# A two-layer decoder: products that nobody reads ahead of TensorE steps, a reordered set of first loads, and another merged order

### What is the reference?

```python
x = ln(x + attn(x))                    # 16 heads of 8, causal, fp32
x = ln(x + einsum("bsei,bse->bsi", proj_out[e] @ relu(proj_in[e] @ x), gate))
                                       # 8 experts, all of them for each row (256 hidden);
                                       # gate[b,s,e] = sum over k of ctx[b,k,s] * (tok[b,k,s] == e)
x = ln(x + moe_top2(x, W1, W2))        # 8 experts, 2 of them for each row, 128 hidden
x = ln(x + causal_mean(x))
x = ln(x + cross_attn(x, ctx, ctx))    # one head; keys and values from ctx
x = ln(x + moe_top2_softmax(x))        # 8 experts, 2 of them for each row, 512 hidden
```

### Which lines change?

Ten products run on a cleared tile before the first constants have landed. Ahead of 35 TensorE steps stand 1 to 9 products of a 128x128 bf16 tile with a 128x512 bf16 tile, 125 in all, written into the bank that the step is about to overwrite; they wait for that bank and for nothing else. The sync engine issues the loads for groups 3 to 7, the zeroing and the later weights only behind the context of group 1. ScalarE waits for the pack of small constants (small_in) where it first reads it. The merged order is another one.

```diff
+IDLE = (   # 673 digits, one for each PE step in its order; 35 of them not zero, sum 125
+    "000000600300000200000120030052050320000501400000000000000000000000000000000000000000000000000000000000000000"
...
+)
 MERGED = (   # the merged order of all steps on all engines; about the same multiset of signs, permuted
-    "334634343C4C5ACCB4AA6(BBA4C%46*C3B6BC4A46(ABBA)B3C4CAB3BCA4CAABBBACC3BBCACA3B6(B46BA(CCABBCACA53BB43BA4CAC%B",
+    "334634343C4C5ACCB4AA6(B4%CB6*4AC3B6BC4A46(ABAB6B3)C4CAB3BCA4CAABBB3CC3B4C334A4CBABA6B(BACCABBCACA5BBBA(ACC%B",
...
             for k in range(PIECES):
                 sp.dma_start(w_raw[:, k], ...).then_inc(w_raw_in[k], 16)
-            sp.dma_start(x_all[:, 1], x_tiles[:, 1]).then_inc(x_in[1], 16)
+            for g in (1, 2):
+                sp.dma_start(x_all[:, g], x_tiles[:, g]).then_inc(x_in[g], 16)
             sp.dma_start(w_out[2], t["w_out2"]).then_inc(w_out_in[2], 16)
-            for g in range(2, GROUPS):
-                sp.dma_start(x_all[:, g], x_tiles[:, g]).then_inc(x_in[g], 16)
-            load_late(0)
-            sp.wait_ge(cleared, 1)
-            ... (zeroing of rows_sorted, owners, w_out[3], b_out: the same lines as below)
+            def load_rest():
+                for g in range(3, GROUPS):
+                    sp.dma_start(x_all[:, g], x_tiles[:, g]).then_inc(x_in[g], 16)
+                load_late(0)
+                sp.wait_ge(cleared, 1)
+                for p in range(len(PARTS)):
+                    sp.dma_start(rows_sorted[p].rearrange("(k n) d -> k n d", k=P),
+                                 rows[3][:, 0, 0:1].to_broadcast([P, BLOCKS[p], D])).then_inc(zeroed, 16)
+                sp.dma_start(owners, t["no_owner"]).then_inc(zeroed, 16)
+                sp.dma_start(w_out[3], t["w_out3"]).then_inc(w_out_in[3], 16)
+                for st in (3, 6):
+                    sp.dma_start(b_out[st][:]..., t[f"b_out{st}"]...).then_inc(b_out_in, 16)
...
                 if kind == "ctx_in" and g + 1 < GROUPS:      # sync engine, in step order
                     sp.wait_ge(light_full[bank_of[u]], turn[u] + 1)
                     load_ctx(g + 1)
+                    if g == 0:
+                        load_rest()
...
             act.wait_ge(act_set_up, 4)                        # scalar engine, before its first step
-            act.wait_ge(small_in, 16)
...
                     if g == 0:                                # its ctx_kv step
                         act.wait_ge(cleared, 3)
+                        act.wait_ge(small_in, 16)
...
                     full(u)                                   # its x_q step
+                    act.wait_ge(small_in, 16)
...
         def _(pe):
+            pe.wait_ge(cleared, 1)
+            for _ in range(10):
+                pe.matmul(mix[:, 1, 0:P], rows[3][:, 0, 0], rows[3][:, 0, 1], start=True, stop=True)
             pe.wait_ge(consts_in, 16)
...
                 taken[bank_of[u]] = u                         # take(u): the bank is free
+                if u == order.light[step]:
+                    idle_products(step, light[:, bank_of[u]])
                 return light[:, bank_of[u]]
...
+            def idle_products(step, bank):
+                for _ in range(idle_before.get(step, 0)):
+                    pe.matmul(bank, identb, causal, start=True, stop=True)
+
+            idle_before = {step: int(n) for step, n in zip(order.on["P"], IDLE)}
...
                     q = js[0] // 4                            # the s_up step
+                    if n >= 2:
+                        pe.wait_ge(hid_done[n % 2], n // 2)
+                    idle_products(step, hid[:, n % 2])
                     if js[0] % 4 == 0:
                         read_out(("rows_turn", p, st, q))
-                    if n >= 2:
-                        pe.wait_ge(hid_done[n % 2], n // 2)
```

More of the change, by code:

```diff
@@ L208 @@
 SIGNS = "ABCDEFGHIJKLMNOPQRSTUVWXYZabcdefghijklmnopqrstuvwxyz0123456789!#$%&()*+,-./:;<=>?@"
-MERGED = (
-    "334634343C4C5ACCB4AA6(BBA4C%46*C3B6BC4A46(ABBA)B3C4CAB3BCA4CAABBBACC3BBCACA3B6(B46BA(CCABBCACA53BB43BA4CAC%B",
[L212 to L230, removed]
@@ new lines @@
+IDLE = (
+    "000000600300000200000120030052050320000501400000000000000000000000000000000000000000000000000000000000000000"
+    "000000000000000000000000000000000000000000000000000000000000000000000000000000000000000000000000000000000000"
+    "000000000000000000000000000000000000000000000000000000000000000000000000000000000000000006510401000210000000"
+    "000000000000000000000000000000000000000000000000000000000000000000000000000000000000928509050000000000000000"
+    "000000000000000000000000000000000000000000000000000000000000000000000000000000000000000000000000000000000020"
+    "142201000000000000000000000000000000000000000000000000000000000000000000000000000920000000000000000000000000"
+    "0000000000000000000000000"
+)
@@ new lines @@
+MERGED = (
+    "334634343C4C5ACCB4AA6(B4%CB6*4AC3B6BC4A46(ABAB6B3)C4CAB3BCA4CAABBB3CC3B4C334A4CBABA6B(BACCABBCACA5BBBA(ACC%B",
+    "BC*A(8C)A!BBA!BA9C!BBAC9ACC89B!BFBGAFCG3CBFC(FGFH(AHABFCGABFBBAHFCGFCBCFHGA%CBF*(BA)HABAB5FCGAFCBCBAAC8HBB3B",
+    "!F4!GA9A!FC96FCBCB839C34!ABABH4FHBAMGACFLGMFCBCBALFCAGHAB(BFBKHFLCGKF(BMFHG3CFC%HA*FBCGA(AB)FB5BAHACFGCFCBB3",
+    "C84HB3!F4!GAA9B!AB6A9CFCB8CBF9!ACAFHBBHABGMAFLCGFMBC3LCFBCA4KF(BBALG(AHBACFGCFCBBFCGAH3BHABKB5FMAFCGAC%BCF*B",
+    "CA8HBBA(H)3BF!4!G3A94!FC9ACB3CBF4C8GAHFB9FHB!AH6FBMGA(LFGFM(LCFGHKABCFBCLACKAMBFBBAHGKCFMBAFBGAFCNxCxFxxGCxA",
+    "x3HxBxB3HFB45AHAFCGFCNBCBFHG8C3!BA!4ABA9B!A9CFCBFNCBC8A9A!B3BHBAH4FMG%FC*LGMFCL6CFBHTGKTA(FLC)BFHBGFAHKBPMAQ",
+    "TPBAQAxCFxxGC3xCBFBC3P46HABA(QFBTBAG5PCAQFCxBBCFxxxGC8HBF!(AHAB!3B%4P(*9P)!AQR9PCTPTQPC8QxRF9xBT!AxGCAxPTBCP",
+    "QPRAQxBxAxBxBPTCTPQCFBxCxAxRPxBAQ3CTTP4HPQPRFBxQTAxBHxPB(PQPAQR3CTPPQCABRPBF(TRGAMTFGCFLC%XF*(BBHAGMAB5FLCAF",
+    "CBBCFGCFcHBG8HWFFHGWAFB!VFWHV)F!GUH9UFYWbGKFLWFVbKAaW!VHVHBU9MVMUXVAbLXUMaCVCZLCUBbKLW8K9bVABCaA!ABBMUBFVGbK",
+    "UMaFGFWNxZFadxGWxZxxZVHxFaxWx(VFAaHGUFCVUCBNZWAaFBGCAAVWBZBWFBFbGAWaNCVZBaWAHVZHFBCUFWWG8VHFWc!VUbFYTVTGU!UV",
+    "FbXVHPaUQb9PTV!PQUHFQxWaxPxHxPVTMZQUPRVxaUxLTWZxQx9PTWPQPR8VxQWx9PxbVxPTTPQU!MFQxRVxaUxGbTPTWxLPPQReFVxgQTFG",
+    "xTxPxPQWhPRKxQFxLHxGTKPMPQPFRQTPHPQFRhGTPFRTFHGFFHGFFHcGFFHGFFHH22M22h2L2M22LJbKLKbaMbKMaXZZndbnxbxxaxxbxaxx",
+    "aZZNaaZWajkZnjWjkbVj2kWjlV2jjlckUNkj2WWja2kZlajnVZkWjbV2UjYbjkja2lljVnbkUlca2UjVZTjTajlVZkUbk2PVnjQUaTkbPWPQ",
+    "2jXjQxlVTPxkxPbxQP2UnjQxRVjxxUbkxTPTaW2PQPxbQxWaxPxlVZRQPWTPTRVjxxjbTQxUbkPPQl2ZRPdajVbTjQUlaPWPakZQnRZaPcTj",
+    "RajTVkWZljna2ZkjbX2jlajkZlj2aZkbj2jbkjnaljkbjla2jcnjlkZaj2WkZj2bjkj2kleanljgjkj2jkjlh2ljWnkj2VljWkjbV2bkUjWj",
+    "Wkj2VlUlkjYWnhjlV2bjjalkbkj2jVl2kUajUVZjbVjbkhUa2ljVnbjklUa2jWlkVj2UlnVUZadXZrWannZWaZVWajVZbkUVjnaUkjWcZ2kj",
+    "rjV2laWjkqj2jkljqZ2knjpbjkjl2bjkjal2ljnkbjla2jqjkZk2qajnqpjjlkrslZnkj2bjp2jkljla2bjkjle2kgjnjkj2jklhjnl2jkqj",
+    "2jkjq2klpjnlqjksjlnkj2jlp2jqkhjlp2jjlksk2jnjkjl2jknjl2jkjhl2jkjl2kjjkjlnj2kjl2jkjl2jkhjl2kjjkjl2jnkjl2jklj2l",
+    "nnnirjkjnjkkj2jl2jkjl2jkmjl2kmjnjrqkj2jkljl2qjkjlp2jkjl2kjnjkjlm2jkmj2jmkqjm2kqm2lpljmqjrsklpjnjkjl2jkjl2jkj",
+    "l2jkjlkjmjkmjljmkqjmjkqmjqpmkmslljpmjqkmlpjjmksjlmjkmjljmkljmlmssqqpqqqppsqps",
@@ L594, in _ @@
                              ).then_inc(w_raw_in[k], 16)
-            sp.dma_start(x_all[:, 1], x_tiles[:, 1]).then_inc(x_in[1], 16)
+            for g in (1, 2):
+                sp.dma_start(x_all[:, g], x_tiles[:, g]).then_inc(x_in[g], 16)
             sp.dma_start(w_out[2], t["w_out2"]).then_inc(w_out_in[2], 16)
-            for g in range(2, GROUPS):
-                sp.dma_start(x_all[:, g], x_tiles[:, g]).then_inc(x_in[g], 16)
-            load_late(0)
-            sp.wait_ge(cleared, 1)
[L601 to L610, removed]
+            def load_rest():
[9 more added lines that the diff above has]
+                for st in (3, 6):
+                    sp.dma_start(b_out[st][:].rearrange("p (e c) -> p e c", e=E),
+                                 t[f"b_out{st}"].rearrange("e p c -> p e c")).then_inc(b_out_in, 16)
             def evicted(step):
```

### What did one profiled run look like?

One profiled execution on the slowest core, in us unless ns is written; L12 is line 12 of the kernel. 1 busy time (PEld: TensorE's weight loads), 2 busy tenths in 40 slices (PEclk: granted clock), 3 DMA queues, 4 the chain that ended last, 5 costly groups with the idle time before them and its releaser, 6 DMA issues.

```text
span 793.4 us, 18112 instructions
## 1 busy us (share of the span) xinstructions
PE 679.6 (86%) x5872; PEld 588.9 (74%) x5872; DVE 526.4 (66%) x2063; ACT 477.9 (60%) x1231; POOL 401.8 (51%) x449
## 2 busy tenths in 40 slices
PE   4857999999999999996899895597997799969870
PEld 3525888888888898884688895387986698869770
DVE  3757878979889886999988845547467266312334
ACT  3635567665656667465776842496766776735562
POOL 2826005152038776436772077771167665777760
PEclk9878999999999999998999998699999999998895
DMA  9930000000002236200213535676564567856522
GB/s 292 306 89 14 2 1 15 2 15 1 2 14 57 65 108 155 65 27 8 74 54 85 160 115 197 196 204 197 142 196 135 155 195 202 242 167 204 165 82 83
DMA packets 113386, 89.01 MB, mean 112 GB/s; under 512 B 21776, under 2 KB 96912, under 8 KB 113024
## 3 DMA queue, kind: packets, MB, share of 16 engines
q1 hardware_dynamic: 103936, 69.10, 30.7%
q0 software_dynamic: 8928, 17.38, 7.2%
q10 hardware_dynamic: 432, 1.39, 0.5%
HBM read 60.51 MB, written 27.52 MB: 111 GB/s over the span
## 4 chain that ended last, share of the span: by engine, by line
PE 57%; POOL 12%; DVE 12%; issue 8%; ACT 5%; DMA 5%; DVEq 0%; SPq 0%; ACTq 0%; POOLq 0%
PE mix L1352 12%; POOL rows_back L748 6%; PE mix L1397 6%; PE hid L1376 5%; POOL rows_sorted L733 4%; PE hid L1334 4%; PE light L1304 3%; PE hid L1335 3%; PE hid L1336 3%; PE light L1292 3%; PE light L1283 3%; DMA rows_back<-rows_done,slot 2%; PE light L1232 2%; PE light L1314 2%; ACT x_all L869 2%
## 5 line engine op out<-in xcount | busy, mean ns | idle before, releaser
L733 POOL DMA_INDIRECT rows_sorted<-x_all,slot x128 | 124.9, 976 | 68.9 <-issue 37.7
L748 POOL DMA_INDIRECT rows_back<-rows_done,slot x112 | 107.6, 961 | 58.6 <-issue 37.4
L903 ACT ACTIVATE hidden_s<-hid,early 128x128 f32<-128x128 f32 x340 | 96.6, 368 | 50.2 <-PE hid L1376 49.5
L1352 PE MATMUL mix<-late 128*128 128x128 f32 x1024 | 125.3, 276 | 0.0
L1352 PEld LDWEIGHTS mix<-late 128*128 128x128 f32 x1024 | 120.7, 192 | 5.7 <-issue 3.8
L1094 DVE TENSOR_TENSOR rows_y<-mix,b_out 128x128 f32<-128x128 f32 x170 | 43.2, 287 | 117.9 <-PE mix L1397 106.3
L889 ACT ACTIVATE late<-hid 128x512 f32<-128x512 f32 x128 | 75.0, 596 | 58.3 <-PE hid L1336 52.5
L1397 PE MATMUL mix<-late,hidden_s 128*128 x680 | 94.4, 283 | 10.1 <-DVE rows_y L1094 7.2
L1376 PE MATMUL hid<-rowsT,early 128*128 128x128 f32 x680 | 95.1, 285 | 8.4 <-ACT rowsT L909 8.4
L1397 PEld LDWEIGHTS mix<-late,hidden_s 128*128 128x128 f32 x680 | 85.8, 198 | 14.4 <-issue 14.1
L1376 PEld LDWEIGHTS hid<-rowsT,early 128*128 128x128 f32 x680 | 85.9, 199 | 12.6 <-ACT rowsT L909 12.4
(11 more groups left out here) (154 smaller groups left out, 1377.9 us busy)
## 6 DMA issues: line engine op xcount, KB each, us to landing
early<-in_w_in SPq DMA_DIRECT2D x85, 258.0 KB, 3.1
rows<-rows_sorted SPq DMA_DIRECT2D x38, 256.0 KB, 3.2
rows_done<-rows_y SPq DMA_DIRECT2D x33, 256.0 KB, 2.6
staged<-in_w_in SPq DMA_DIRECT2D x85, 64.5 KB, 2.0
rows_sorted<-rows SPq DMA_DIRECT2D x2, 1984.0 KB, 12.6
x_all<-in_x SPq DMA_DIRECT2D x8, 256.0 KB, 7.7
rows_sorted<-x_all,slot POOLq DMA_INDIRECT x128
late<-in_w_out SPq DMA_DIRECT2D x1, 2048.0 KB, 11.3
```

The lines of the kernel that those rows point to most:

```text
L733: pool.indirect_dma_start(out=rows_sorted[p], out_offset=bass.IndirectOffsetOnAxis(slot[p, st][:, TILES * k + i, c:c + 1], 0), in_=x_all[: ...
L748: pool.indirect_dma_start(out=rows_back[n % 2][:, c, i], out_offset=None, in_=rows_done[p], in_offset=bass.IndirectOffsetOnAxis(slot[p, st ...
L903: ins = act.activation(hidden_s[st][:, k % 2, j * P:(j + 1) * P], hid[:, n % 2, j * P:(j + 1) * P], ACT.Relu, bias=staged[st][:, r, place[ ...
L1352: ins = pe.matmul(mix[:, m % 2, i * D:(i + 1) * D], hidden[:, k % 2, c, i * P:(i + 1) * P], w_out[2][:, e, c], start=(c == 0), stop=(c == ...
```

### How fast was the old version?

| | |
|---|---|
| time, median of 3 runs | 797.01 us (795.02 to 797.21) |
| the profiled execution | 795.16 us, span 793.4 us |
| TensorE (PE) products busy | 679.6 us, 86% |
| VectorE (DVE), ScalarE (ACT), GpSimd (POOL) busy | 66%, 60%, 51% |
| mean granted clock of TensorE | 0.944 |

### Did it help?

Change in run time: -2.6%.

The kernel takes 774.72 us (median of 4 runs, 773.5 to 781.27) against 797.11 us (795.02 to 797.67); the ratio is 0.9744, 95% interval 0.9695 to 0.9793, which is 20 us less of 797 by the ratio and 22 us by the medians. The profiled execution was the slowest of the new kernel's runs, 781.27 us with a span of 779.2 us, so its span is only 14.2 us shorter than that of before; at the last scatter of rows, near 673 us, it leads by 17.4 us.

The account below looks back on a forecast made before the run. Bounds: the attention chain waiting for loads in the first 60 us, and later TensorE gaps. Start 12, later gaps 3, order 1: 797 - 12 - 3 - 1 = 781 us, put at 783 for waits taking some back; range 774 to 791.

Parts of the forecast that it names:

- the context load: Second group's context load, issued at 40 us behind bulk loads, landing at 46.9 us: issued earlier, about 6 us go.
- the later products: TensorE's later gaps: 360 to 380 us and those near the end may give 1 us each; 3 us in all.
- the clock at the start: TensorE at about half clock after early gaps: ten products ahead give 1.7 us, the work after 45 us 2 us.
- the order: New merged order of steps, whole kernel: 1 us gained, with several us of doubt either way.
- The copy that waited for a pack of constants it does not read: ScalarE's copy of xT_in at 9.20 us waited for the ffn_pack load; without that wait about 2.4 us go.
- the first four 512-column passes: Start of kernel: four fp32 products took 3.75 us against 1.02 us for two later; ten products ahead can give 1.7 us.
- the second dip: TensorE's clock at 0.56 at 45 to 50 us; the half-clock work after 45 us was priced at 2 us.
- GpSimd sets the chain from 480 to 520 us: At 480 to 520 us GpSimd's row transfers set the chain, one after another, so warming TensorE buys little.
- the "slower" story of the forecast: Half of 125 products run past their operands' arrival, new order loses 8 us in row stages: about 803 us; slower 0.03.
- The deduction of 1 to 2 us for waits that take something back: Whole kernel: other waits take back some of the start's gain, so 783 us was said instead of 781 us.

### Why was the prediction right or wrong?

The gain has three causes of about equal size, and the new order is the largest. In a series that adds the parts one by one, the time went from 797.1 to 790.5 us with the new first loads (6.5 us by the ratios to the kernel before), to 782.7 us with the new order (8.1 us) and to 777.6 us with the products at the start (5.7 us), of 20 us in all (797 to 777 by the ratio, 774.7 by the median); the 81 later products give nothing that was resolved. Each share is known to a few us, since the intervals of neighbouring steps overlap. The forecast was 783 us, 14 us less: the direction was right, and the measured 774.7 us lies at the lower edge of the range. That it lies inside is in part luck: the context load was priced 3 us too high and the later products 3 us, the clock at the start 2 us and the order 7 us too low.

The copy that waited for a pack of constants it does not read, 2.4 us: right. With the loads alone the copy starts at 6.87 instead of 9.20 us.

The context load of the second group, 6 us: mis-sized, 2.9 us. The forecast itself had the numbers, VectorE busy until 44.1 us and the load landed at 46.9 us, and then took the length of the issue and the load in the chain of waits (1.69 and 5.11 us) as what would go. A chain names what came last; when that is taken away, time goes back only to the next thing that was needed, here VectorE's reduction of the gates, which ends at 44.1 us. In the whole change the term is not there at all: with the old loads put back and all else kept, the load had landed before VectorE came to it at 50.67 us, because the new order comes to it later. What was left of the first loads then is the wait for the constants: 2.40 us in the trace, 2.5 us of lead in the timelines up to 370 us, and a time of 779.7 us against 774.7 us, 3.3 us by the ratios.

The clock at the start, 1.7 + 2 = 3.7 us: mechanism right, too small. With the new loads and the new order but no products the granted clock (1.00 is 2.4 GHz, 0.50 is 1.2 GHz) was 0.61 and 0.50 at 15 to 25 us and 0.68, 0.50 and 0.50 at 45 to 60 us; with the 10 and the 44 products it was 1.00 in all of them, and the time fell from 782.7 to 777.6 us. The first row maximum of attention started 2.4 us earlier and the fifth 4.6 us. The forecast had priced the first four 512-column passes and the second dip, and left out the first dip, between them, which stands in the windows of the kernel before as 0.83 and 0.50 at 15 to 25 us. The Trainium skill, page "TensorE: Matmul & The Clock Gate", Part 1: The HAM clock gate, says that the throttled state is the default and that activity releases it. The traces agree: the same four 512-column passes took 3.75 us in the kernel before, 3.78 us with the new loads alone, and 1.96 us behind ten products on zeros.

GpSimd sets the chain from 480 to 520 us, so warm products buy little there: the runs agree. Two scatters of rows that start 31.3 us apart in the kernel before (486.4 and 517.7 us) start 31.4 us apart in the new kernel, with the 38 unread products of that stretch and without them. The 81 later products, which stand for the 3 us that the forecast took for the later gaps, changed the ratio from 0.9745 to 0.9744, with several us either way open. Twenty of them stand at a place where the operands of the next steps come at about the time that the bank is free; there the trace shows idle products for 2.32 us ahead of transposes that otherwise start at 358.45 us, and 1.8 us lost by 380 us. So part of the "slower" story of the forecast (products that run past the arrival of their operands) did happen, on a small scale.

The order, 1 us with several in doubt: this is the term that was furthest off. It is worth 8.1 us. With the order of before up to 450 us and the new one behind it, the kernel took 783.6 us, against 790.5 us with the old and 782.7 us with the new throughout, so most of it is earned behind 450 us. There the old order lets TensorE stand 3.4 us for VectorE's readouts and 4.6 us at one 512-column product whose input is a layer norm; the new one places that product twelve steps later, and 1.5 us of the wait is left. That these waits are the cause is read from the traces; many other steps moved with them, and none was moved alone. The kernel before shows these waits as 4.7 us for readouts between 520 and 600 us, the largest that TensorE has in that stretch, and 4.58 us at the product that starts at 602.16 us. The forecast put the order down as noise around zero because the sign strings say nothing to a reader; the two lists of steps, laid beside the waits of that stretch, would have shown what moves.

The forecast also added the parts up as if each were worth the same beside any other. For the first 350 us the traces speak against that: at the first scatter of rows all products together lead by 5.3 us with the new order and by 2.95 us with the old one, where the lead is gone by the scatter at 470 us. That the 20 products near 350 us eat it is argued from where it goes and was not tried alone. For the whole time the difference is not resolved: 5.8 us with the new order and 1.6 us with the old one (789.1 against 790.5 us) by the ratios, but 2.9 and 2.2 us at the last scatter.

The deduction of 1 to 2 us for waits that take something back had its counterpart at the end: with the start products the last scatter starts 21.5 us earlier than before and the profiled span is only 15.9 us shorter. TensorE's wait for the load of the rows just scattered explains 0.7 us of it (5.0 against 4.3 us); what sets that last stretch was not tested.

### What carries over to other kernels?

Price a late load by the idle time of the engine that needs it, not by the load's length in the chain. Products that nobody reads pay where the engine would wait anyway and the chain goes through its next work; where operands are nearly there each costs its full time, at the lower clock twice that. In a kernel with fixed step lists, the places of steps can be worth as much as all the loads (here 6.5 us behind 450 us, against 6.5 us for the loads alone): compare the lists beside the waits of each stretch.

### What did the runs show of the hardware?

Five products of 512 bf16 columns took 1.24 us where the granted clock was 1.00 (at 353.69 us in the kernel after) and 2.32 us where it was 0.52 (at 358.50 us), which is 0.22 and 0.43 us for each further one, since a single one took 0.38 and 0.60 us. The Trainium skill, page "TensorE: Matmul & The Clock Gate", Part 1: The HAM clock gate, gives 215.7 and 426.7 ns from start to start at 2.4 and 1.2 GHz; these groups agree. In the first 15 us the granted clock of the windows can't be used: it says 1.00 from 5 to 15 us also in the kernels without products at the start, where the four fp32 passes of 512 columns took 3.75 and 3.78 us, against 1.96 us behind ten other products; the durations tell it. Between executions of one and the same kernel the mean granted clock differed with the time: 779.2 us of span at 0.967, 772.6 at 0.971 and 771.5 at 0.976 in three runs of the kernel after. One such difference can be placed: with the same steps and products in that stretch, the trace of the whole change has 0.50 at 646 to 648 us behind a wait of 1.37 us, that with the old first loads has 1.00 behind a wait of 0.50 us, and 2.4 us go there.
